# Idle products of TensorE with 512 bf16 columns instead of 128 f32 ones, and more of them in the first waits

## The chip, the cores and the metric

One Trainium2 chip, all 8 NeuronCores, one launch. The metric is the device time of the slowest core in microseconds (us). The batch of 64 graphs is split eight ways: every core computes the whole similarity matrix for itself and the two layers for its own 8 batch entries. No core waits for another.

## The reference

```python
def _layernorm(x, axis=-1, eps=1e-05): ...

def ada_gcn(xn, weight, bias):            # xn: 512 x 64 x 128, weight = adj
    x_norm = xn / maximum(norm(xn, axis=-1), 1e-12)
    mean_sim = einsum('nbl,mbl->nm', x_norm, x_norm) / B      # 512 x 512, over all 64 entries
    idx = top_k(mean_sim, k + 1)                              # k = 153
    A = where(mask, mean_sim, 0)
    An = dinv[:, None] * A * dinv[None, :]
    return einsum('sd,sbl->dbl', An, einsum('nbl,lo->nbo', xn, weight)) + bias

x = _layernorm(x + L0(x, adj, bias))
x = _layernorm(x + L1(x, adj, W_lang, W_grav, W_V, W_O, gate_logit, log_sigma))
```

x is 64 x 128 x 512, f32. L1 is a graph layer with two kernels (cosine and Gaussian) over the 128 nodes of each entry; it is not touched here.

## The kernel before

The program has three stages. `similarity` computes the 512 x 512 similarity over all 64 entries ("slices") of x. `graph_and_weights` finds the top 153 of each row and prepares products of weights. `layers` runs both layers on the core's own 8 entries, in two groups of four. The change is in `similarity` alone.

Work in `similarity` is ordered by hand. x comes in 12 chunks of 2, 2, 2, 2, 4, 4, 8, ... slices (`CHUNKS`), loaded by SyncE into `x_ring`, a ring of 32 slices. The scaled slices are handled in 33 units (`UNITS`), the first two of one slice and the others of two. For each chunk k a chain of norm steps runs over the engines:

- `square k` (ScalarE, L280) squares the chunk as soon as it has landed, and `one k` and its like (VectorE, L256) add the slices together.
- `reduce k` (TensorE, L361) sums over partitions with four products of 2, 4 or 8 columns. Each f32 product shows as two records, so a reduce of a small chunk is "x8".
- `root k` (ScalarE, L288) and `invert k` (VectorE, L320 and L324) make the inverse norms, written wide into `inv_wide`.
- `expand k` (TensorE, L369) transposes them into a bank: four transposes.

For each unit u, `scale u` (VectorE, L333) multiplies x by the expanded norms, `hi u` (ScalarE, L295) rounds to the f32r part, `lo u` (VectorE, L339) subtracts it, and `gram u` (TensorE, L380, L383, L388) adds the unit's nine products per slice to the banks of the similarity. `slots_free` lets at most 8 scaled slices be in flight.

Every engine works through its own list in order (`TENSOR_BEFORE`, `SCALAR_BEFORE`, `VECTOR_BEFORE`: what stands ahead of unit u). The beginning of each list is:

```python
TENSOR: reduce0 expand0 reduce1 expand1 reduce2 reduce3 expand2 | gram0 | gram1 | expand3 | gram2
SCALAR: square0 square1 root0 square2 root1 square3 | hi0 | root2 | hi1 | root3 square4 | hi2
VECTOR: one0 invert0 one1 one2 scale0 invert1 scale1 one3 scale2 invert2 | lo0 | lo1 | scale3 invert3 two4 | lo2 | scale4
```

Chunks 0 to 3 hold slices 0 to 7, so scale3 (unit 3, slices 4 and 5) needs expand2, and scale4 needs expand3.

Into the waits of TensorE's list `keep_warm` puts products that nobody reads: zeros times zeros into bank 5. `WARM[0]` of them run at the very start, behind the clearing of `idle_tile` by VectorE (L342), and `WARM[n + 1]` behind the n-th norm step ahead of unit 0: so `WARM[1]` stands behind reduce0, `WARM[3]` behind reduce1 and `WARM[5]` behind reduce2. The gram products write banks 0 to 5 later and begin with start=True.

Of the kernel before, what the change touches and what calls it, by code (L numbers as in the profile page):

```python
# [7 lines left out]
F32 = mybir.dt.float32  # L8
F32R = mybir.dt.float32r
BF16 = mybir.dt.bfloat16  # L10
# [3 lines left out]
P = 128  # L14
B, L, N = 64, 128, 512
# [39 lines left out]

HH = ((0, 1), (1, 3), (1, 2), (2, 3))
HH_DIRECT = (2, 3)
WARM = (13, 2, 0, 3, 0, 1, 0, 0)
LATER_LOADS_AFTER = len(CHUNKS) - 1


# [37 lines left out]
def tile_cols(t):  # L99
    return slice(t * P, (t + 1) * P)  # L100


def steps_before(order, pair):

    return [(step.rstrip("0123456789"), int(step.lstrip("abcdefghijklmnopqrstuvwxyz")))
            for step in order.get(pair, "").split()]
# [20 lines left out]
def gated_graph_block(nc, x, adj, bias, w_lang, w_grav, w_v, w_o_t, gate, log_sigma, x_own, out):  # L127


    with ExitStack() as whole:  # L130
# [13 lines left out]
        def later_loads(sp):  # L144
# [7 lines left out]
            for name, source in (("l", w_lang), ("g", w_grav), ("v", w_v), ("o", w_o_t)):  # L152
                sp.dma_start(raw[name][:], source.rearrange("(t p) d -> p t d", p=P)).then_inc(weights_in, 16)

        similarity(nc, sb, sem, c, banks, x, later_loads)
        kept = {name: (sb(name + "_hi", [P, NT, N], F32R), sb(name + "_lo", [P, NT, N], F32R))
                for name in ("graph", "ml", "mg", "vo")}
# [33 lines left out]
def similarity(nc, sb, sem, c, banks, x, later_loads):  # L191
# [3 lines left out]
    with ExitStack() as scope:  # L195
        def buf(name, shape, dt):
            return sb(name, shape, dt, scope)
# [1 line left out]
        x_ring = buf("x_ring", [P, RING_ROWS, N], F32)  # L199
        sq = buf("sq", [P, 2, ROWS_MAX, N], F32)  # L200
        idle = buf("idle", [P, 1], F32)
        idle_tile = buf("idle_tile", [P, P], F32)
        root = buf("root", [P, 2, NT, ROWS_MAX], F32)
        inv = buf("inv", [P, 2, NT, ROWS_MAX], F32)
        inv_wide = buf("inv_wide", [P, 2, NT, P], F32)
# [4 lines left out]
        def norm_bank(k):  # L210
            return banks[6 + k % 2]
# [9 lines left out]
        def ss(k):  # L221
            return sq[:, k % 2, 0, :]
# [7 lines left out]
        def units_until(row):  # L230

            return UNIT_OF[row - 1] + 1
# [10 lines left out]
        def fold_done(half, k):  # L243

            for done, order in ((folded_pool, pool_folds), (folded_here, vector_folds)):
                for n, (step, chunk) in enumerate(order):
                    if chunk == k and FOLD_HALF[step] == half:
                        return done, n + 1
# [10 lines left out]
        with nc.Block() as block:  # L259
            @block.sync  # L260
            def _(sp):
                for k, rows in enumerate(CHUNKS):
                    if FIRST_ROW[k + 1] > RING_ROWS:
                        sp.wait_ge(scaled, units_until(FIRST_ROW[k + 1] - RING_ROWS))
                    sp.dma_start(x_ring[:, ring_rows(FIRST_ROW[k], rows), :],
                                 x[FIRST_ROW[k]:FIRST_ROW[k] + rows].rearrange("b (p j) n -> (b p) j n", j=rows)
                                 ).then_inc(x_in[k], 16)
                    if k == LATER_LOADS_AFTER:
                        later_loads(sp)
# [82 lines left out]
            @block.tensor  # L352
            def _(pe):
                def reduce(k):

                    rows = CHUNKS[k]
                    pe.wait_ge(*fold_done(1, k))
                    if k >= 2:
                        pe.wait_ge(scaled, units_until(FIRST_ROW[k - 1]))
                    for t in range(NT):  # L360
                        last = nc.tensor.matmul(norm_bank(k)[:, t * rows:(t + 1) * rows], ss(k)[:, tile_cols(t)],  # L361
                                                c["rows"][rows][:], start=True, stop=True)
                    last.then_inc(reduced, 1)

                def expand(k):

                    pe.wait_ge(widened, k + 1)
                    for t in range(NT):
                        last = nc.tensor.transpose(norm_bank(k)[:, tile_cols(t)], inv_wide[:, k % 2, t, :],  # L369
                                                   c["ident"][:])  # L370
                    last.then_inc(expanded, 1)

                def gram(u):
                    pe.wait_ge(lo_ready, u + 1)
                    for n in range(FIRST_SLICE[u], FIRST_SLICE[u + 1]):
                        start, stop, s = n == 0, n == B - 1, n % SLICE_SLOTS
                        blocks = xn_hi[:, s, :].rearrange("p (m n) -> p m n", m=NT)
                        for t in range(NT):
                            left = xn_hi[:, s, tile_cols(t)]
                            nc.tensor.matmul(banks[t][:], left, xn_lo[:, s, :], start=start, stop=False,  # L380
                                             skip_group_check=True)
                            a, b = HH[t]
                            last = nc.tensor.matmul(hh(banks, t).rearrange("p (m n) -> p m n", n=P), left,  # L383
                                                    blocks[:, a:b + 1:b - a, :], start=start and t in (0, 2), stop=stop,
                                                    skip_group_check=True)
                            if t == 0:
                                a, b = HH_DIRECT
                                nc.tensor.matmul(banks[0][:, a * P:(b + 1) * P], left, xn_hi[:, s, a * P:(b + 1) * P],  # L388
                                                 start=False, stop=stop, skip_group_check=True)
                    last.then_inc(grams_done, 1)  # L390

                def keep_warm(products):
                    for _ in range(products):
                        nc.tensor.matmul(banks[5][:, 0:P], idle_tile[:], idle_tile[:], start=True, stop=True)

                pe.wait_ge(idle_filled, 1)
                keep_warm(WARM[0])
                pe.wait_ge(filled, FILLED)  # L400
                norms = {"reduce": reduce, "expand": expand}
                for u in range(UNITS_ALL):
                    for n, (step, k) in enumerate(steps_before(TENSOR_BEFORE, u)):
                        norms[step](k)
                        if u == 0:
                            keep_warm(WARM[n + 1])
                    gram(u)


def hh(banks, t):  # L410

    return banks[4 + t // 2][:, (t % 2) * 2 * P:(t % 2 + 1) * 2 * P]
# [1271 lines left out]
```

## Time and profile before

| | |
|---|---|
| median of 3 runs | 306.36 us (305.17 to 306.7) |
| the profiled execution, its own time | 307.02 us |
| span of its slowest core (core 1) | 305.3 us |
| spans of the eight cores | 299.9 to 305.3 us |
| TensorE busy on core 1 | 279.7 us (92%), 1502 products |
| VectorE busy on core 1 | 238.9 us (78%) |
| ScalarE busy on core 1 | 153.9 us (50%) |

A span runs from the first to the last instruction of a core. The profile shows busy time for each engine (PE is TensorE's products, PEld its weight loads, DVE VectorE, ACT ScalarE), the TensorE clock that was granted (1.00 is 2.4 GHz, 0.50 is 1.2 GHz), and, for an instruction, how long its engine sat idle before it and what released it.

### The profile page before, as it was taken

The page shows a single profiled execution, that of the slowest core. Times are in us where ns is not written, and L with a number is a line of the kernel's source. Part 1 is how long each engine was busy: PE and PEld are TensorE (multiplying, and loading weights), DVE is VectorE, ACT ScalarE, POOL GpSimd, SP SyncE. Part 2 cuts the span into 40 slices and gives each one's busy share as a digit, 9 for nine tenths or more (in the row PEclk, how much of TensorE's full clock was granted, in tenths as well). Part 3 has the DMA queues.
Part 4 walks back from the last instruction along what each step waited for, and adds up shares of the span by engine and source line. Part 5 has one row for each costly group of instructions (what it writes and reads, how often), then busy time and mean ns, then how long its engine had stood idle before and what let it go on. Part 6 is the DMA issues. An engine that isn't in the chain of part 4 may idle for free.

```text
span 305.3 us, 4095 instructions; the slowest of 8 cores (299.9 to 305.3 us)
## 1 busy us (share of the span) xinstructions
PE 279.7 (92%) x1502; PEld 235.5 (77%) x1502; DVE 238.9 (78%) x424; ACT 153.9 (50%) x253; POOL 47.1 (15%) x53
## 2 busy tenths in 40 slices
PE   7599999999999899999759598899999999999992
PEld 7498889887888688875658596486888988887870
DVE  1577999999999995907999949939797555577984
ACT  4453936747418232408574445524546343736874
POOL 3000000000000000006655207352000020121320
PEclk9758799999999999999967789999999999999997
DMA  8999604474699000005000000003100000000033
GB/s 199 302 319 324 232 2 130 181 243 131 221 297 306 18 2 0 2 0 137 1 0 3 0 3 2 1 0 81 59 0 0 2 0 1 2 0 1 0 140 137
DMA packets 7318, 26.56 MB, mean 87 GB/s; under 512 B 1024, under 2 KB 1152, under 8 KB 6272
## 3 DMA queue, kind: packets, MB, share of 16 engines
q1 hardware_dynamic: 7296, 26.28, 27.4%
q8 instruction: 12, 0.20, 0.3%
q14 instruction: 10, 0.08, 0.1%
HBM read 24.18 MB, written 2.10 MB: 86 GB/s over the span
## 4 chain that ended last, share of the span: by engine, by line
PE 33%; DVE 16%; issue 4%; ACT 1%; DVEq 0%; ACTq 0%
PE bank L1070 8%; PE bank L1068 8%; PE bank L1069 8%; DVE left L811 2%; DVE w_rows L817 1%; DVE work L712 1%; PE bank L539 1%; PE bank L572 1%; PE bank L571 1%; PE bank L573 1%; PE bank L1095 1%; DVE left L758 1%; PE bank L1076 1%; DVE top L800 1%; DVE above L753 1%
## 5 line engine op out<-in xcount | busy, mean ns | idle before, releaser
L380 PE MATMUL bank<-xn_lo,xn_hi 128*128 128x512 f32 x256 | 97.9, 412 | 1.5 <-DVE xn_lo L339 1.4
L383 PE MATMUL bank<-xn_hi 128*128 128x256 f32 x256 | 73.0, 285 | 0.0
L380 PEld LDWEIGHTS bank<-xn_lo,xn_hi 128*128 128x128 f32 x256 | 49.9, 195 | 10.9 <-DVE xn_lo L339 2.6
L295 ACT ACTIVATE xn_hi<-xn 128x1024 fp32r<-128x1024 f32 (+1 forms) x33 | 33.7, 1029 | 35.2 <-DVE xn L333 28.0
L383 PEld LDWEIGHTS bank<-xn_hi 128*128 128x128 f32 x256 | 50.0, 195 | 0.0
L333 DVE TENSOR_TENSOR xn<-x_ring,bank 128x1024 f32<-128x1024 f32 (+1 forms) x33 | 38.2, 1181 | 4.6 <-PE bank L369 4.6
L339 DVE TENSOR_TENSOR xn_lo<-xn,xn_hi 128x1024 fp32r<-128x1024 f32 (+1 forms) x33 | 38.6, 1186 | 1.6 <-ACT xn_hi L295 1.6
L256 DVE TENSOR_TENSOR sq<-sq 128x512 f32<-128x512 f32 (+2 forms) x26 | 31.5, 1218 | 7.7 <-ACT sq L280 7.6
L280 ACT ACTIVATE sq<-x_ring 128x2048 f32<-128x2048 f32 (+1 forms) x18 | 30.4, 1713 | 10.4 <-DMA x_ring<-in_x 6.9
L673 POOL TENSOR_TENSOR xw_lo<-raw_l,xw_hi 128x512 fp32r<-128x512 f32 x4 | 5.0, 1282 | 136.2 <-ACT xw_hi L586 136.2
L388 PE MATMUL bank<-xn_hi 128*128 128x256 f32 x64 | 18.5, 289 | 0.0
L1457 DVE TENSOR_TENSOR t_lo<-bank,t_hi 128x512 fp32r<-128x512 f32 x16 | 10.7, 682 | 6.6 <-ACT t_hi L1242 6.5
L361 PEld LDWEIGHTS bank<-rows,sq 128*128 128x128 f32 x96 | 13.4, 215 | 1.9 <-issue 0.9
L388 PEld LDWEIGHTS bank<-xn_hi 128*128 128x128 f32 x64 | 12.4, 194 | 2.9
L1242 ACT ACTIVATE t_hi<-bank 128x512 fp32r<-128x512 f32 x16 | 9.3, 593 | 10.3 <-PE bank L1070 10.2
L361 PE MATMUL bank<-rows,sq 128*128 128x8 f32 (+2 forms) x96 | 13.5, 265 | 0.7 <-DVE sq L256 0.7
L369 PE MATMUL bank<-ident,inv_wide 128*128 128x128 f32 x48 | 8.7, 311 | 4.9 <-DVE inv_wide L324 4.9
L539 PE MATMUL bank<-raw_o,raw_v 128*128 128x512 f32 x24 | 10.9, 596 | 0.5 <-PEq L259 0.5
L369 PEld LDWEIGHTS bank<-ident,inv_wide 128*128 128x128 f32 x48 | 6.3, 159 | 6.4 <-DVE inv_wide L324 6.1
L546 PE MATMUL bank<-xw_hi 128*128 128x512 f32 (+3 forms) x16 | 6.5, 409 | 4.9 <-ACT vo_hi L638 2.6
L1216 ACT ACTIVATE sd<-moments,eps 128x1 f32<-128x1 f32 x16 | 4.7, 295 | 12.4 <-DVE moments L1435 12.3
L637 ACT ACTIVATE full<-bank 128x128 f32<-128x128 f32 (+3 forms) x17 | 6.4, 374 | 7.8 <-PE bank L546 7.3
(272 smaller groups left out, 634.1 us busy)
## 6 DMA issues: line engine op xcount, KB each, us to landing
x_ring<-in_x SPq DMA_DIRECT2D x6, 2048.0 KB, 11.5
x_ring<-in_x SPq DMA_DIRECT2D x4, 512.0 KB, 7.6
x_ring<-in_x SPq DMA_DIRECT2D x2, 1024.0 KB, 14.3
x_sb<-in_x_own SPq DMA_DIRECT2D x8, 256.0 KB, 7.2
out<-raw_o SPq DMA_DIRECT2D x8, 256.0 KB, 2.1
raw_l<-in_L_gnn_W_lang SPq DMA_DIRECT2D x1, 1024.0 KB, 13.6
raw_g<-in_L_gnn_W_grav SPq DMA_DIRECT2D x1, 1024.0 KB, 16.6
raw_v<-in_L_gnn_W_V SPq DMA_DIRECT2D x1, 1024.0 KB, 19.1
```

Source lines behind the costliest of these rows:

```text
L256: engine.tensor_tensor(sq[:, k % 2, 0:half, :], sq[:, k % 2, 0:half, :], sq[:, k % 2, half:2 * half, :], ALU.add).then_inc(done, 1)
L280: nc.scalar.activation(sq[:, k % 2, first:last, :], x_ring[:, ring_rows(FIRST_ROW[k] + first, last - first), :], ACT.Square).then_inc(squa ...
L295: nc.scalar.activation(xn_hi[:, slots(u), :], xn[:, slots(u), :], ACT.Copy).then_inc(hi_ready, 1)
L333: nc.vector.tensor_tensor(xn[:, slots(u), :], x_ring[:, ring_rows(FIRST_SLICE[u], UNITS[u]), :], norm_bank(k)[:, None, :].to_broadcast([P, ...
L339: nc.vector.tensor_tensor(xn_lo[:, slots(u), :], xn[:, slots(u), :], xn_hi[:, slots(u), :].bitcast(F32), ALU.subtract).then_inc(lo_ready, 1)
L361: last = nc.tensor.matmul(norm_bank(k)[:, t * rows:(t + 1) * rows], ss(k)[:, tile_cols(t)], c["rows"][rows][:], start=True, stop=True)
L380: nc.tensor.matmul(banks[t][:], left, xn_lo[:, s, :], start=start, stop=False, skip_group_check=True)
L383: last = nc.tensor.matmul(hh(banks, t).rearrange("p (m n) -> p m n", n=P), left, blocks[:, a:b + 1:b - a, :], start=start and t in (0, 2), ...
L388: nc.tensor.matmul(banks[0][:, a * P:(b + 1) * P], left, xn_hi[:, s, a * P:(b + 1) * P], start=False, stop=stop, skip_group_check=True)
L1068: nc.tensor.matmul(out_ap, lh, rh, start=first, stop=False)
L1069: nc.tensor.matmul(out_ap, lh, rl, start=False, stop=False)
L1070: return nc.tensor.matmul(out_ap, ll, rh, start=False, stop=last)
```

## The change

The idle tile becomes a 128 x 512 tile of bf16 zeros; an idle product takes its first 128 columns as weights and all 512 as the moving operand, and writes the whole of bank 5. Before, weights and moving operand were the same 128 x 128 f32 tile. The numbers of idle products go from 13, 2, 3, 1 to 25, 5, 7, 3: 40 products instead of 19.

```diff
-WARM = (13, 2, 0, 3, 0, 1, 0, 0)
+WARM = (25, 5, 0, 7, 0, 3, 0, 0)
@@ similarity
-        idle_tile = buf("idle_tile", [P, P], F32)
+        idle_tile = buf("idle_tile", [P, N], BF16)
@@ keep_warm
-                        nc.tensor.matmul(banks[5][:, 0:P], idle_tile[:], idle_tile[:], start=True, stop=True)
+                        nc.tensor.matmul(banks[5][:], idle_tile[:, 0:P], idle_tile[:], start=True, stop=True)
```

## Rows read from the trace of the kernel before

**Rows 1.** The page, the span in 40 equal slices: busy tenths and granted clock.
```profile
DVE  1577999999999995907999949939797555577984
PEclk9758799999999999999967789999999999999997
```

**Rows 2.** The cores: span and mean granted clock.
```profile
core 1: 305.3 us, clock 0.937
core 2: 300.0 us, clock 0.955
...
core 6: 304.8 us, clock 0.937
```

**Rows 3.** Products of L383 on cores 1, 6, 2: ns min/median/max, first and last start.
```profile
L383 PE MATMUL bank<-xn_hi x256: 274/280/415, 20.3 to 136.7; 128*128 128x256 f32 x128
...
L383 PE MATMUL bank<-xn_hi x256: 273/281/416, 19.9 to 136.3; 128*128 128x256 f32 x128
...
L383 PE MATMUL bank<-xn_hi x256: 274/280/415, 18.4 to 133.7; 128*128 128x256 f32 x128
```

**Rows 4.** Busy time by stretch, core 1: PE, PEld, DVE, ACT, POOL, clock, DMA.
```profile
60.00:100.00 40.00, 39.05 (x236) 33.63 (x234) 39.36 (x38) 22.25 (x21) 0.00 (x0) 1.00 0.74 237
```

**Rows 5.** Order of time, VectorE, scale4 on cores 1, 6, 2: start, duration, idle before.
```profile
25.68 1.22 DVE L333 TENSOR_TENSOR xn<-x_ring,bank 128x1024 f32<-128x1024 f32 x1 [1.52 <-PE bank L369]
...
25.32 1.22 DVE L333 TENSOR_TENSOR xn<-x_ring,bank 128x1024 f32<-128x1024 f32 x1 [1.53 <-PE bank L369]
...
22.86 1.22 DVE L333 TENSOR_TENSOR xn<-x_ring,bank 128x1024 f32<-128x1024 f32 x1 [0.63 <-PE bank L369]
```

**Rows 6.** Order of time, core 1, the chain before the first gram.
```profile
6.41 1.02 PE L361 MATMUL bank<-rows,sq 128*128 128x2 f32 x8 [0.70 <-DVE sq L256]
...
8.84 0.66 PE L369 MATMUL bank<-ident,inv_wide 128*128 128x128 f32 x4 [0.85 <-DVE inv_wide L324]
...
11.34 1.06 ACT L280 ACTIVATE sq<-x_ring 128x1024 f32<-128x1024 f32 x1 [3.26 <-issue]
...
14.35 1.11 PE L369 MATMUL bank<-ident,inv_wide 128*128 128x128 f32 x4 [2.90 <-DVE inv_wide L324]
...
15.26 1.71 PE L361 MATMUL bank<-rows,sq 128*128 128x2 f32 x8
...
17.21 0.20 DVE L320 RECIPROCAL inv<-root 128x8 f32<-128x8 f32 x1 [0.49 <-ACT root L288]
...
20.09 1.22 DVE L333 TENSOR_TENSOR xn<-x_ring,bank 128x1024 f32<-128x1024 f32 x1 [1.01 <-PE bank L369]
```

**Rows 7.** Idle products of L396: core 1 from 1 to 4 us, core 6 to 7 us.
```profile
L396 PE MATMUL bank<-idle_tile x13: 411/421/582, 1.1 to 3.8; 128*128 128x128 f32 x13
...
L396 PE MATMUL bank<-idle_tile x26: 420/422/579, 1.1 to 6.6; 128*128 128x128 f32 x26
```

**Rows 8.** Busy time by stretch, core 1, around the changes of the clock.
```profile
11.00:12.00 1.00, 0.45 (x3) 0.16 (x1) 0.00 (x0) 0.66 (x1) 0.00 (x0) 0.50 0.95 356
...
24.00:25.00 1.00, 1.00 (x6) 0.86 (x5) 0.16 (x1) 0.83 (x1) 0.00 (x0) 0.70 1.22 410
...
31.00:32.00 1.00, 0.82 (x5) 0.82 (x6) 1.00 (x2) 1.00 (x1) 0.00 (x0) 0.71 0.99 311
```

**Rows 9.** 512-column products: core 1 in the chain that ended last, then core 0 in order of time.
```profile
196.35 0.23 PE bank L572
...
160.16 0.63 PE L546 MATMUL bank<-graph_hi,graph_lo 128*128 128x512 f32 x1
160.59 0.63 PE L546 MATMUL bank<-graph_hi 128*128 128x512 f32 x1
```

**Rows 10.** Order of time, core 1, the same product of two slices.
```profile
25.95 0.40 PE L380 MATMUL bank<-xn_lo,xn_hi 128*128 128x512 f32 x1
...
27.46 0.40 PE L380 MATMUL bank<-xn_lo,xn_hi 128*128 128x512 f32 x1
```

**Rows 11.** Order of time, core 6: ScalarE squares chunk 2.
```profile
9.68 1.06 ACT L280 ACTIVATE sq<-x_ring 128x1024 f32<-128x1024 f32 x1
```

## The prediction

> **What bounds the kernel now.** I read the list of cores first, since the slowest one is the metric. Their spans differ by more than 5 us although all do the same work, and the two slowest, 1 and 6, have the lowest mean clock [rows 2]. The slices of the page show the clock below full in two places: the first eighth of the span and again around 150 to 190 us [rows 1]. The change can only touch the first.
>
> Then I asked where a delay of the first 25 us goes. VectorE is nearly solid from there to beyond 100 us: 39.36 of 40 us [rows 4]. So what VectorE loses before its last early wait is never caught up. The reader can check it across cores: scale4 starts at 25.68, 25.32 and 22.86 us on cores 1, 6 and 2 [rows 5], and the last L383 product starts at 136.7, 136.3 and 133.7 [rows 3]. The difference is 111.0, 111.0 and 110.8: start-up delay arrives at the end of the similarity one for one. From there to the end of the span cores 1, 6 and 2 need 168.6, 168.5 and 166.3 us [rows 2, 3]; these other 2.3 us come with the clock's dips between 150 and 190 us, and they depend on how the dips fall on the work.
>
> On core 1 the delay itself is three waits of VectorE for TensorE or what hangs on it: 0.49 us ahead of invert2, 1.01 ahead of scale3 [rows 6] and 1.52 ahead of scale4 [rows 5], 3.0 together. All three lie where TensorE has half the clock: it fell at about 11 us and came back between 24 and 25 [rows 8]. Before it fell TensorE had only two idle products, then four transposes, a reduce of 2-column products and three more idle products; it came back after some 5 us of dense gram work. Core 1 had the full clock for the reduce of 1.02 us and the expand of 0.66 (rows at 6.41 and 8.84 us) [rows 6]; at half clock they take 1.71 and 1.11.
>
> **The clock at the start.** The granted clock reads 1.00 from time zero, but the durations say otherwise: the idle products take 421 ns on core 1 up to 4 us and 422 ns on core 6 up to their end at 7 us [rows 7], against a minimum of 275 later. So every core starts at half clock, and the starting burst raises it, on core 1 after some 3 us and on core 6 only at about 7. The Trainium skill ("TensorE: Matmul & The Clock Gate", What's actually happening) says that the default state is throttled and that activity releases it. By that rule the trace's durations, not its clock column, are right for the first microseconds; taking the column instead, 25 products would end at 1.1 + 25 x 0.23 = 6.9 us.
>
> **What the change costs.** No row shows a bf16 product. The nearest are f32r products of 512 columns: 0.23 us from start to start at full clock and 0.43 at half (160.16 to 160.59) [rows 9]. The old idle products come close: 12 steps from record to record in 2.7 us at half clock, two records to a product, 0.45 [rows 7]. So per product nothing changes, and the count rises from 19 to 40. From below, the row bounds the price by its 512 columns at 2.4 GHz, 0.21; from above I allow 0.28, the shortest record of the old kind. I take 0.23. Clearing 512 instead of 128 columns on VectorE may start the burst up to 0.5 us later (bound: a whole 128x512 pass is 0.69); I take nothing, as the burst is not what the chain waits for on core 1.
>
> Core 1: 25 products are 7 at 0.43 until about 4.1 us and 18 at 0.23, end 8.3 us. Reduce0 starts there and not at 6.41. Then 1.02 for reduce0, 5 x 0.23 for the idle products, end 10.5; expand0 to 11.1, reduce1 to 12.1, 7 x 0.23, end 13.7. Nobody misses this time, since chunk 2 is only squared at 11.34, root0 (9.5) stands before it, and expand1 can't start before 14.35 [rows 6]. That is the cover, 0.6 us of it; past it each microsecond delays scale1 and scale2.
>
> **What it saves.** TensorE now has idle or real products without a pause from 1.1 to 13.7 us, and I expect the clock to stay full. Core 1 then: expand1 14.35 to 15.0, reduce2 to 16.0, root2 and so invert2 wait for nothing (VectorE is ready at 16.7): minus 0.49. Three idle products 0.7, reduce3 to 17.7, expand2 to 18.4: scale3 could start at 20.09 - 1.01 - 0.49 = 18.6, no wait left. Gram0 and gram1 are two slices of 1.51 us at full clock [rows 10], 18.4 to 21.4, expand3 to 22.1, and VectorE is ready at 25.68 - 3.02 = 22.7. All 3.0 us are saved; VectorE is the next to be late, and it is busy without a gap from there.
>
> Core 6: its clock rises at 7, so the burst is 14 x 0.43 + 11 x 0.23, end 9.7. Reduce0 to 10.7, root0 10.9, and ScalarE squares chunk 2 only behind it: 10.9 instead of 9.68 [rows 11]. Five products, expand0 to 12.5, reduce1 to 13.5, seven products to 15.1, expand1 to 15.8, reduce2 16.8, three products 17.5, reduce3 18.5, expand2 19.2. Scale3 starts at 19.2; core 1 has 25.68 - 1.52 - 20.09 = 4.1 us from there to scale4, so scale4 at 23.3 instead of 25.32: 2.0 saved. Core 2, by the same sum, starts scale4 some 0.4 us later than before, at 300.4 in all, and is not the slowest.
>
> Spans: core 1 305.3 - 3.0 = 302.3, core 6 304.8 - 2.0 = 302.8. The profiled execution took 1.7 us more than its span, so 302.8 + 1.7 = 304.5; the runs' median lies 0.7 below that execution: 303.8. Which core meets a late rise and which the late dips is drawn anew in each execution; a core with core 1's data and an early rise would end at 302.3, and the 2.3 us of the late dips need not meet either. I take 303.5. With 0.28 a product core 6 loses 40 x 0.05 = 2.0 us again and gains nothing: 304.8 + 1.7 - 0.7 = 305.8. With 0.21 it gains 40 x 0.02 = 0.8 more: 303.0.
>
> **Rivals.**
>
> *The clock falls again before the first gram.* Between 13.7 and 18.4 us core 1 has two expands, two reduces and three idle products. Speaking for it: at 28.5 to 31.4 us the same kind of work, a reduce and a wait, cost core 1 the clock once more (0.71 in the slice from 31 us) [rows 8]. Against: the three products and eight transposes stand between. If it falls near 16 and stays down until the grams have raised it, three products cost 1.3 and reduce3 1.71: expand2 ends at 20.1 as now, grams run at half clock, and only about 0.6 us is left: 305.8; if it falls at 18, about 2 us are saved. The Trainium skill (same page, Part 4: PE-mode transpose) says that a transpose doesn't count as busy the same way, which would make this rival stronger: half the work in that gap are transposes. Chance 0.15.
>
> *The late dips get milder too*: if the slowest core's late part is 166.3 instead of 168.5, 301.3. Chance 0.07.
>
> *The change does nothing for the slowest core*: the clock falls around 11 us as before, or the gain is hidden behind a late chunk of x: 306.4. For it: these are still zeros, and the columns streamed per product by time are those of before. Chance 0.08.
>
> *Slower: the burst stands in the way.* If bf16 zeros don't raise the clock at all, 25 x 0.43 end at 11.9, reduce0 13.6, five products 15.7, expand0 16.8, reduce1 18.5, seven 21.5, expand1 22.6, reduce2 24.3, three 25.6, reduce3 27.3, expand2 28.4: scale3 is 8.3 us late on core 1, and even if the wait of 1.52 ahead of scale4 went, 6.8 would be left: 313. It decides from the point where expand2 ends after 20.1 us. Against: the f32 zeros did raise it [rows 7]. Chance 0.08.
>
> **Chances and range.** The forecast has 0.62, with its own range 302.3 to 305.0. About 0.5% (1.5 us) is what a measurement of this kernel can tell from no change. Faster: 0.62 + 0.07 + 0.06 of the first rival = 0.75. Same: 0.09 + 0.08 = 0.17. Slower: 0.08. The range goes from 301.3 (milder dips) to 306.0 (the first rival and the dear product) and leaves out no effect and slower, 0.16, and a little at the low end.
>
> **What the profile after would show.** L396 with 40 products, weights reloaded or not, the starting burst ending at 8 to 10 us; clock 1.00 from 5 to beyond 18 us on most cores; on core 1 no wait of VectorE for L369 before 26 us; scale4 at 22 to 23.5 us on all cores; the last L383 product at 133 to 134.5. Wrong would be: clock 0.50 anywhere between 12 and 24 us on the slowest core, or reduce0 later than 10 us. The prediction fails if the clock needs more than these products give, or if the late dips grow by what is saved here.

## The result and the profile after

The changed kernel takes 302.97 to 303.51 us (303.12, 303.27, 302.97 and 303.51), the kernel before on the same chip 306.4. In five further executions of the changed kernel (312.0 to 327.9 us) cores of one die or of both had a lower granted clock for a long stretch, and such executions are left out of the ratios. The ratio is 0.990, with an interval of 0.9872 to 0.9928. The prediction was 303.5.

The cores of the changed kernel, span and mean granted clock; those named before [rows 2] and the one that is now the slowest:

```profile
core 1: 300.7 us, clock 0.975
core 2: 298.3 us, clock 0.977
...
core 5: 301.4 us, clock 0.959
core 6: 298.9 us, clock 0.978
```

Core 1 is 4.6 us shorter than before and core 6 5.9; the slowest core is now core 5 with 301.4, 3.9 us below the slowest of before. The profiled execution took 303.12 us, again 1.7 more than its slowest span.

The page of the changed kernel, busy tenths of VectorE, granted clock, and the idle products:

```profile
DVE  1599999999999995617999869939797465577984
...
PEclk9998999999999999999958699999999999999997
...
L396 PE MATMUL bank<-idle_tile 128*128 128x512 bf16 x40 | 12.1, 463 | 1.3 <-DVE idle_tile L342 1.3
```

Each page is that of its kernel's slowest core. Of the dip of the clock in the first five slices [rows 1] an 8 is left: core 5's clock dips once at 27 to 31 us. The dip around 150 to 190 us is as deep as before.

Busy time by stretch on core 1 (PE, PEld, DVE, ACT, POOL, clock, DMA):

```profile
11.00:12.00 1.00, 1.00 (x10) 0.82 (x9) 1.00 (x3) 0.13 (x1) 0.00 (x0) 1.00 0.91 311
...
60.00:100.00 40.00, 38.67 (x233) 33.00 (x232) 39.37 (x38) 19.19 (x19) 0.00 (x0) 1.00 0.64 204
```

Where TensorE had stood at half clock and been busy 45% of the microsecond [rows 8], it is busy without a pause at full clock. In the dense stretch VectorE is as solid as before, 39.37 of 40 us [rows 4].

Core 1 in order of time (start, duration, engine, operation, idle time ahead where there was any):

```profile
1.26 7.90 PE L396 MATMUL bank<-idle_tile 128*128 128x512 bf16 x25 [1.26 <-DVE idle_tile L342]
...
9.00 0.95 PE L361 MATMUL bank<-rows,sq 128*128 128x2 f32 x8
...
9.81 1.24 PE L396 MATMUL bank<-idle_tile 128*128 128x512 bf16 x5
...
10.07 1.06 ACT L280 ACTIVATE sq<-x_ring 128x1024 f32<-128x1024 f32 x1
...
11.98 0.68 DVE L333 TENSOR_TENSOR xn<-x_ring,bank 128x512 f32<-128x512 f32 x1
...
17.51 1.22 DVE L333 TENSOR_TENSOR xn<-x_ring,bank 128x1024 f32<-128x1024 f32 x1
...
21.49 1.22 DVE L333 TENSOR_TENSOR xn<-x_ring,bank 128x1024 f32<-128x1024 f32 x1
```

Reduce0 starts at 9.00 us, 2.6 later than before [rows 6], and yet scale3 starts at 17.51, 2.6 earlier, and scale4 at 21.49, 4.2 earlier [rows 5]. Neither has an idle time in brackets: from 13.0 us on, behind a wait of 0.16 ahead of invert1, VectorE works without a gap. On the eight cores scale4 starts at 20.8 to 22.5 us (before: 22.9 to 25.7). The last idle product at half clock starts at 4.2 to 6.4 us, and from 7 us to at least 27 the clock is full on all of them.

The last product of L383 starts at 132.5 on core 1 and at 131.9 to 133.4 on all; from scale4 to it are 111.0 us on core 1, as before [rows 3, 5]. The gain at the start arrives at the end of the similarity one for one.

### The profile page after: what moved, and what is told of

Same layout as the page of the kernel before. It is cut to its first block, busy times and chain, and to the rows that moved or that the text cites. A ratio compares the mean times of both kernels' runs of the same rounds, so it can differ in the third digit from the quotient of the medians.

```text
span 301.4 us, 4099 instructions; the slowest of 8 cores (298.3 to 301.4 us)
## 1 busy us (share of the span) xinstructions
PE 280.1 (93%) x1504; PEld 229.7 (76%) x1504; DVE 238.7 (79%) x424; ACT 154.1 (51%) x253; POOL 47.2 (16%) x53
## 4 chain that ended last, share of the span: by engine, by line
PE 34%; DVE 16%; issue 4%; ACT 1%; DVEq 0%; ACTq 0%
PE bank L1070 8%; PE bank L1068 8%; PE bank L1069 8%; DVE left L811 2%; DVE w_rows L817 1%; DVE work L712 1%; PE bank L539 1%; PE bank L573 1%; PE bank L572 1%; PE bank L571 1%; PE bank L1095 1%; DVE left L758 1%; PE bank L1076 1%; DVE top L800 1%; DVE above L753 1%
## 5 line engine op out<-in xcount | busy, mean ns | idle before, releaser
L380 PE MATMUL bank<-xn_lo,xn_hi 128*128 128x512 f32 x256 | 96.0, 405 | 2.2 <-DVE xn_lo L339 2.1
L383 PE MATMUL bank<-xn_hi 128*128 128x256 f32 x256 | 72.0, 281 | 0.0
L380 PEld LDWEIGHTS bank<-xn_lo,xn_hi 128*128 128x128 f32 x256 | 48.7, 190 | 11.6 <-DVE xn_lo L339 3.6
L383 PEld LDWEIGHTS bank<-xn_hi 128*128 128x128 f32 x256 | 49.0, 191 | 0.0
L388 PE MATMUL bank<-xn_hi 128*128 128x256 f32 x64 | 18.3, 286 | 0.0
L388 PEld LDWEIGHTS bank<-xn_hi 128*128 128x128 f32 x64 | 12.2, 190 | 2.8
L396 PE MATMUL bank<-idle_tile 128*128 128x512 bf16 x40 | 12.1, 463 | 1.3 <-DVE idle_tile L342 1.3
L361 PEld LDWEIGHTS bank<-rows,sq 128*128 128x128 f32 x96 | 11.7, 191 | 1.5 <-DVE sq L256 0.7
L361 PE MATMUL bank<-rows,sq 128*128 128x8 f32 (+2 forms) x96 | 11.9, 249 | 0.0
L1216 ACT ACTIVATE sd<-moments,eps 128x1 f32<-128x1 f32 x16 | 4.8, 298 | 12.4 <-DVE moments L1435 12.2
L288 ACT ACTIVATE root<-bank 128x32 f32<-128x32 f32 (+2 forms) x12 | 2.2, 183 | 15.7 <-PE bank L361 15.7
## 6 DMA issues: line engine op xcount, KB each, us to landing
raw_v<-in_L_gnn_W_V SPq DMA_DIRECT2D x1, 1024.0 KB, 16.4
```

## The late part: what makes the other 2 us

The other part of the spread between cores lies behind the similarity. From the last L383 product to the end of the span a core of the changed kernel needs either 166.4 to 166.5 us (cores 2, 6, 7) or 167.7 to 168.4 (cores 0, 1, 3, 4, 5). The same two groups were there before (166.1 to 166.4, and 167.9 to 168.6 on cores 1, 5 and 6; cores 1, 6 and 2 are those of [rows 2, 3]). What the longer group loses, it does not lose by working at half clock: `rest`, the first instruction of VectorE's list shown below, starts 30.2 us behind the last L383 product on cores of either group (162.86 on core 0, 162.04 on core 2), though their dips differ. The time is lost behind it, where VectorE and GpSimd meet. On core 0 of the changed kernel, in order of time:

```profile
162.54 1.55 POOL L685 TENSOR_TENSOR mg_lo<-full,mg_hi 128x512 fp32r<-128x512 f32 x1 [2.68 <-ACT mg_hi L638]
162.86 1.26 DVE L779 TENSOR_SCALAR rest<-count 128x4 f32<-128x4 f32 x1
...
166.55 1.68 POOL L685 TENSOR_TENSOR mg_lo<-full,mg_hi 128x384 fp32r<-128x384 f32 x2 [2.46 <-ACT mg_hi L638]
167.16 0.40 DVE L789 TENSOR_TENSOR bad<-bad 128x4 f32<-128x4 f32 x1
167.68 0.80 DVE L807 TENSOR_TENSOR top<-top,past 128x8 f32<-128x8 f32 x4
```

And on core 2 of the same execution:

```profile
162.04 0.16 DVE L779 TENSOR_SCALAR rest<-count 128x4 f32<-128x4 f32 x1
162.83 1.29 POOL L685 TENSOR_TENSOR mg_lo<-full,mg_hi 128x512 fp32r<-128x512 f32 x1 [3.78 <-ACT mg_hi L638]
...
165.25 0.15 DVE L789 TENSOR_TENSOR bad<-bad 128x4 f32<-128x4 f32 x1
165.51 0.48 DVE L807 TENSOR_TENSOR top<-top,past 128x8 f32<-128x8 f32 x4
```

VectorE's `rest` has 4 elements in a row and takes 0.16 us. Where GpSimd's subtraction of `mg_lo` has begun before it, it takes 1.26 and ends with that subtraction (164.12 and 164.09). `bad` and `top` meet the second subtraction, 0.40 for 0.15 and 0.80 for 0.48. Together core 0 loses 1.10 + 0.25 + 0.32 = 1.67 us on the chain that chooses the last of the top 153, of the 1.8 to 1.9 by which its late part is longer than those of cores 2, 6 and 7. The core that comes to `rest` 0.8 us ahead of GpSimd loses nothing. In both kernels the stretched instructions stand on exactly the cores of the longer group. Which one it is depends on when GpSimd comes: `rest` (L779), the first `bad` right behind it (L781, 1.14 us instead of 0.17 on core 5 of the change), or `past` (L784), whose four instructions take 1.69 us together on core 1 of before, where core 2 has 0.64:

```profile
167.08 1.69 DVE L784 TENSOR_SCALAR past<-rank,rest 128x16 f32<-128x16 f32 x4
```

The Trainium skill ("SBUF — State Buffer", Who interferes with whom) says that VectorE and GpSimd share a pair of ports as an exclusive lock, held for a whole instruction; the trace agrees for `rest` and the subtraction of `mg_lo`, 1.26 us against 0.16.

The clock has a part in it all the same: it sets when GpSimd comes. The subtraction waits for a product of TensorE (through `mg_hi`, L638), and the two groups differ in how late TensorE is back at full clock. In the microsecond from 160 the clock reads 0.50 on cores 2, 6 and 7 and 0.72 to 1.00 on the five others. Cores 0 and 2:

```profile
160.00:161.00 1.00, 1.00 (x6) 0.84 (x5) 0.93 (x5) 0.00 (x0) 0.00 (x0) 1.00 0.03 8
...
160.00:161.00 1.00, 1.00 (x4) 0.78 (x3) 1.00 (x5) 0.00 (x0) 0.00 (x0) 0.50 0.00 0
```

On core 0 the subtraction comes 0.3 us ahead of `rest`, on core 2, with the longer dip, 0.8 us behind it and clear of the short instructions. All traces but e12's sort in this way: where a dip lasts until 0.6 us ahead of `rest` or beyond it, nothing is stretched (31 cores), and where the last dip ends 0.9 to 3.6 us ahead of it, one of the instructions is (68 cores); five cores of e10 and e11 have no dip there. No run moved the dips alone, so this link is read and not tested. So the prediction's reading, that the late 2.3 us come with the clock's dips, holds for where the dips lie; that a milder dip would give them back is put in doubt, and the last three experiments below test it.

## The experiments

All change the changed kernel. The ratios are to the kernel before on the same chip.

### Form or number

```diff
 e1_f32_many: the old tile and product, the new numbers
-        idle_tile = buf("idle_tile", [P, N], BF16)
+        idle_tile = buf("idle_tile", [P, P], F32)
-                        nc.tensor.matmul(banks[5][:], idle_tile[:, 0:P], idle_tile[:], start=True, stop=True)
+                        nc.tensor.matmul(banks[5][:, 0:P], idle_tile[:], idle_tile[:], start=True, stop=True)
 e2_bf16_few: the new tile and product, the old numbers
-WARM = (25, 5, 0, 7, 0, 3, 0, 0)
+WARM = (13, 2, 0, 3, 0, 1, 0, 0)
```

> The old tile (128 x 128 f32) with the new numbers 25, 5, 7, 3. Theory A, streamed columns: an f32 product of 128 columns keeps TensorE as long as a bf16 one of 512 (0.43 us at half clock, 0.22 at full in both traces), so only the number counts: clock full from 5 to beyond 24 us, scale4 at 20.8 to 22.5 us, time that of the changed kernel, about 303.2 us. Rival B, the form: wide bf16 products are what holds the clock; then it falls between 8 and 16 us as before, scale4 at 23 to 25.7, 305 to 306.4 us.

> The new tile (128 x 512 bf16) with the old numbers 13, 2, 3, 1. Theory A, streamed columns: like the kernel before, the clock falls at 8 to 11 us on every core, scale4 at 22.9 to 25.7, about 306.4 us. Rival B, the form: full clock through the first 24 us and about 303.2 us.

e1: 303.52 us, ratio 0.9895 (0.988 to 0.991). e2: 306.6 us, ratio 1.0 (0.9987 to 1.0013). The whole gain is in the numbers. The two products are alike for TensorE, and e1's on core 0 show why (ns min/median/max, two records to a product):

```profile
L396 PE MATMUL bank<-idle_tile x80: 274/275/581, 1.1 to 16.1; 128*128 128x128 f32 x80
```

The forty start between 1.1 and 16.1 us; the forty of bf16 with 512 columns run from 1.26 to 16.0 on core 1 of the change. And scale4 starts at 21.5 to 22.4 us on all cores, as in the change. In e2 the clock falls between 8.8 and 11.3 us on the cores, on core 1 at 10:

```profile
10.00:11.00 1.00, 0.92 (x5) 0.92 (x6) 0.63 (x2) 0.00 (x0) 0.00 (x0) 0.59 0.96 328
...
25.05 1.22 DVE L333 TENSOR_TENSOR xn<-x_ring,bank 128x1024 f32<-128x1024 f32 x1 [1.41 <-PE bank L369]
```

### Burst or waits

```diff
 e3_burst_only
-WARM = (25, 5, 0, 7, 0, 3, 0, 0)
+WARM = (25, 2, 0, 3, 0, 1, 0, 0)
 e4_waits_only
+WARM = (13, 5, 0, 7, 0, 3, 0, 0)
```

> The new tile, 25 products in the starting burst, but 2, 3, 1 in the later waits. Theory A: the burst carries the clock to about 9 us; the later waits are too thin and it falls between 11 and 17 us on most cores, so a part of the gain only: scale4 of the slowest core near 24.8, 305.4 us. Rival C, the burst is all that matters: full clock to the first gram, 303.2 us or less, as fewer products stand in the chain.

> The new tile, 13 products at the start and 5, 7, 3 in the later waits. Theory A: between the end of the burst (5.7 to 6.6 us) and the first reduce TensorE is idle for up to 1.7 us, so the clock falls at 8 to 11 us on some cores and not on others; once down, 5, 7 and 3 products at 0.43 us make the chain longer than before. Slowest core's scale4 near 25.9, 306 to 306.8 us, with a wide spread over cores. Rival D, the waits are all that matters: 303.2 us or less, since reduce0 starts up to 3 us earlier.

e3: 305.67 us, 0.9969 (0.9957 to 0.9981). e4: 305.42 us, 0.9955 (0.9932 to 0.9979), with single executions from 302.3 to 307.8; the ratio is without the two longest, 307.3 (the profiled one) and 307.8, and flatters e4 a little. Neither half gives the whole gain, and e4's 305.42 is less than the 306 to 306.8 expected of it. In e3 the clock rises on time and falls later than before, between 11.4 and 16.9 us on seven cores. Core 4 of e3:

```profile
12.00:13.00 1.00, 1.00 (x8) 0.54 (x7) 0.81 (x3) 0.48 (x2) 0.00 (x0) 0.83 1.05 320
13.00:14.00 1.00, 1.00 (x5) 0.55 (x4) 1.00 (x3) 1.00 (x2) 0.00 (x0) 0.50 1.06 311
...
24.33 1.22 DVE L333 TENSOR_TENSOR xn<-x_ring,bank 128x1024 f32<-128x1024 f32 x1 [1.26 <-PE bank L369]
```

e4 is the more instructive one. Three cores keep the clock and start scale4 at 19.8 to 21.0 us, two of them earlier than any core of the change, as their reduce0 starts at 6.3 to 7.4 us and not at 8.3 to 9.5. The five others lose it, at 8.2 to 16.4 us. On core 1 the short burst leaves TensorE ahead of its data, and it sits idle:

```profile
12.00:13.00 1.00, 0.32 (x2) 0.00 (x0) 0.44 (x1) 0.84 (x3) 0.00 (x0) 1.00 0.94 373
13.00:14.00 1.00, 0.00 (x0) 0.00 (x0) 0.97 (x4) 0.93 (x2) 0.00 (x0) 1.00 1.15 401
14.00:15.00 1.00, 0.52 (x4) 0.51 (x4) 1.00 (x3) 0.51 (x1) 0.00 (x0) 0.87 0.83 254
...
26.24 1.22 DVE L333 TENSOR_TENSOR xn<-x_ring,bank 128x1024 f32<-128x1024 f32 x1 [1.38 <-PE bank L369]
```

The engine is nearly idle from 12.3 to 14.5, the clock goes to half just after work has come back, and the core pays for it until 26.24. So the long burst seems to have a second use beside raising the clock: it moves TensorE's work later, against the data, and closes the later gap. That is read from the cores; no run separates it.

### Fewer columns, and none at all

```diff
 e5_bf16_narrow: the new numbers, 128 columns of bf16
-                        nc.tensor.matmul(banks[5][:], idle_tile[:, 0:P], idle_tile[:], start=True, stop=True)
+                        nc.tensor.matmul(banks[5][:, 0:P], idle_tile[:, 0:P], idle_tile[:, 0:P], start=True, stop=True)
 e7_none
-WARM = (25, 5, 0, 7, 0, 3, 0, 0)
+WARM = (0,) * 8
```

> The new numbers 25, 5, 7, 3, but each idle product has 128 bf16 columns instead of 512. Theory A, streamed columns: a product keeps TensorE for about 0.11 us at half clock, the burst ends at 4 us with a quarter of the columns, so the clock is not raised or falls again by 10 us, and comes back only with the grams: scale4 of the slowest core 24.5 to 26 us, 305.5 to 306.8 us. Rival E, the number of products decides: full clock through the first 24 us, 303.2 us.

> No idle products at all. Theory A: the clock stays at half until the grams have raised it (20 to 25 us), but no product stands in the chain: reduce0 starts at 6 to 7.4 us, scale3 near 19, scale4 of the slowest core 25.1 to 25.6 us; the old numbers bought next to nothing, 305.6 to 306.4 us. Rival G, the 19 products of the kernel before were already worth their place: 308 us or more.

e5: 306.35 us, 0.9997 (0.9982 to 1.0013). e7: 306.87 us, 0.9999 (0.9982 to 1.0017). Forty thin products do no more than none, and none does no worse than the 19 of before: those were worth nothing. Core 4 of e7 shows a trap:

```profile
L361 PEld LDWEIGHTS bank<-rows,sq x32: 287/333/338, 7.4 to 17.7; 128*128 128x128 f32 x32
...
12.00:16.00 4.00, 3.03 (x15) 2.94 (x16) 2.98 (x6) 1.67 (x3) 0.00 (x0) 1.00 1.03 342
...
24.67 1.22 DVE L333 TENSOR_TENSOR xn<-x_ring,bank 128x1024 f32<-128x1024 f32 x1 [1.49 <-PE bank L369]
```

The clock column reads 1.00, but a weight load takes 333 ns, where the same loads of L361 take 186 to 192 on core 1 of the change. It is so on all eight cores of e7: they stand at half clock from the start until the dense work of the grams has raised it, and the column reads 1.00 all the while.

### The price of the burst, and how long it must be

```diff
 e6_burst_40
-WARM = (25, 5, 0, 7, 0, 3, 0, 0)
+WARM = (40, 5, 0, 7, 0, 3, 0, 0)
 e8_burst_18
+WARM = (18, 5, 0, 7, 0, 3, 0, 0)
 e9_early_respread
+WARM = (18, 5, 0, 11, 0, 4, 0, 0)
```

> 40 instead of 25 products in the starting burst, later waits as in the changed kernel. Theory C, the burst stands ahead of reduce0 and its cover was nearly used up: 15 more products of 0.22 us make reduce0 3.2 us later, the clock stays full, scale4 of the slowest core goes from 22.5 to about 25.5 us: 306.2 us. Rival F, the norm chain has room since x lands late: 303.2 to 304 us.

> 18 products in the burst, 5, 7, 3 in the waits. Theory A: reduce0 starts 1.5 us earlier than with 25; cores that keep the clock reach scale4 at 20 to 21.5 us, but on some the clock falls between 10 and 17 us, and one such core sets the time: slowest scale4 between 23 and 25, 303.5 to 305.5 us, with a wider spread of runs. Rival H, the cover of the later waits suffices and only the delay of the burst is saved: 302.0 us.

> 18, 5, 11, 4 instead of 25, 5, 7, 3: the same 38 to 40 products, but seven fewer ahead of reduce0 and four more in the wait for chunk 2. Theory A: the burst delays reduce0 less, and the two cores that lost the clock near 15 us in the run with 18, 5, 7, 3 keep it: scale4 at 20 to 22.5 us on all cores, the slowest set by when chunk 2 lands, 302.3 to 303.2 us. Rival H, a burst of 18 is too short whatever follows: some core loses the clock by 10 us and the time is 304 us or more.

e6: 306.4 us, 0.9997 (0.9982 to 1.0012). The 15 products more push reduce0 to 11.2 to 12.2 us, and scale4 to 23.7 to 24.7, 2.2 to 2.9 later than in the change, though the clock stays full. Core 3 of e6:

```profile
1.26 11.07 PE L396 MATMUL bank<-idle_tile 128*128 128x512 bf16 x40 [1.26 <-DVE idle_tile L342]
...
12.17 0.95 PE L361 MATMUL bank<-rows,sq 128*128 128x2 f32 x8
```

15 products at 0.215 us are 3.2, and the time rose by 3.2 from 303.2, scale4 by somewhat less: past the cover nearly all of each product is paid, and 15 too many cost as much as the change gains.

e8: 0.9903 (0.987 to 0.9935), from executions of 302.0 to 305.75. The profiled one, whose rows follow, took 307.2 and is not in the ratio, which flatters e8 too. The six cores that kept the clock start scale4 at 19.8 to 21.0, but cores 5 and 7 lost it; core 7, idle from 12 to 14:

```profile
12.00:13.00 1.00, 0.00 (x0) 0.00 (x0) 0.83 (x2) 0.85 (x3) 0.00 (x0) 1.00 0.82 303
...
14.00:15.00 1.00, 0.88 (x6) 0.68 (x6) 1.00 (x3) 0.12 (x1) 0.00 (x0) 0.82 0.99 336
...
25.98 1.22 DVE L333 TENSOR_TENSOR xn<-x_ring,bank 128x1024 f32<-128x1024 f32 x1 [1.51 <-PE bank L369]
```

e9 puts five of the seven products taken from the burst into the two later waits. Every core kept the clock, scale4 starts at 20.2 to 21.8 (core 7: 21.82), about 0.7 us before the change, and the time is 303.3 us, 0.9899 (0.9878 to 0.9921), just above the 302.3 to 303.2 expected and not to be told from the change. Its slowest core has a late part of 168.8.

### The late part: the clock or GpSimd

```diff
 e10_late_idle: 36 idle products, on a free bank, in TensorE's late waits
+LATE_AFTER = {3: 11, 4: 8}
+LATE_BAD, LATE_DEGREE = 13, 4
+                if n in LATE_AFTER:
+                    keep_warm(LATE_AFTER[n])
...
+                    keep_warm(LATE_DEGREE)
...
+                    keep_warm(LATE_BAD)
                     pe.wait_ge(bad_ready, 1)
 e11_both: e10, with the numbers of e9 at the start
 e12_pool_later: GpSimd's last kind of product waits for VectorE's chain
+                if (kind, t) == ("mg", NT - 1):
+                    pool.wait_ge(past_ready, NT)
```

> The changed kernel with 36 more idle products in the stage behind the similarity, into bank 3: 11 behind ml2, 8 behind ml1, 13 ahead of the wait for bad_ready, 4 ahead of the first degrees. Theory I, the dips between 145 and 180 us cost the slowest core the difference between 168.4 and 166.3 us behind its last gram: clock full there, every core's late part 166.3 or less, 301.1 us. Rival J, VectorE sets the pace there and the products only stand in the chain: 303.2 us or more.

> Both together: 18, 5, 11, 4 at the start and the 36 late products. If theories A and I hold, the slowest core has scale4 at 22 us and a late part of 166.3: 300.5 us. If the rivals hold, 303 us or more.

> The changed kernel with one more wait on GpSimd: its subtraction for the product mg3 waits until VectorE has made past (four short instructions behind rest and bad), so it can't be running when VectorE reaches them. Theory K: on five cores of the changed kernel one of VectorE's short instructions (rest, bad) lasts 1.14 to 1.27 us instead of 0.16 exactly while that subtraction of 1.3 to 1.6 us runs, and a second meeting costs up to 0.7 us and 0.3 us more; cores without it need 166.4 us behind the last gram, the others 167.7 to 168.4. With the wait, every core has rest and bad at 0.15 to 0.17 us and a late part of 166.4 us: 301.3 us. Rival I, the clock's dips set the late part, or the wait only moves the stall: 168.3 us on the slowest core, 303.2 us. Rival L, the later subtraction holds up the products behind it: above 303.5 us.

e10: 303.48 us, 0.9908 (0.9877 to 0.994), no gain over the change. It held the clock through on core 2, and on cores 5 and 6 but for one dip from about 170 us (0.96 over the stretch below). Core 2 of e10, a stretch of 40 us:

```profile
145.00:185.00 40.00, 33.59 (x217) 26.58 (x219) 35.08 (x93) 23.23 (x62) 17.32 (x15) 1.00 0.01 2
```

The same stretch on core 2 of the change:

```profile
145.00:185.00 40.00, 30.60 (x183) 27.08 (x182) 35.15 (x97) 23.12 (x62) 17.68 (x15) 0.87 0.01 2
```

Clock 1.00 instead of 0.87 over 40 us, and core 2's late part is 167.1 us instead of 166.4. With the clock's dips gone nothing was won; if work at half clock made the 2 us, cores 2, 5 and 6 of e10 would be the quickest. They need 167.0 to 167.2, more than cores 4 and 7 of the same execution (166.6 and 166.4) that kept their dips, and less than cores 0, 1 and 3 (168.1 to 168.2). And `rest` takes 1.25 or 1.26 us on cores 0, 1 and 3 and 0.15 to 0.17 on the five others.

Why 167.0 to 167.2 and not 166.4? On these three cores TensorE is not slowed, so GpSimd's subtraction comes earlier still, some 2.4 us ahead of `rest`, and meets the pair of instructions before it, `left`: 1.92 or 1.93 us for two, where core 4 of e10 has 1.29. Core 2 of e10 (its line numbers are 11 higher):

```profile
160.89 1.30 POOL L696 TENSOR_TENSOR mg_lo<-full,mg_hi 128x512 fp32r<-128x512 f32 x1 [1.27 <-ACT mg_hi L649]
...
161.42 1.92 DVE L769 SCALAR_TENSOR_TENSOR left<-above,work 128x512 f32<-128x512 f32 x2
```

e11 (302.89 us, 0.9889, 0.9866 to 0.9913) sorts in the same way: `rest` of 1.25 or 1.26 and a late part of 168.1 to 168.5 on cores 0, 4, 6 and 7, `rest` of 0.15 to 0.17 and 166.1 to 167.2 on cores 1, 2, 3 and 5. In the four executions of before, the change, e10 and e11, 32 cores in all, there is no exception: one of `rest`, `bad` and `past` is stretched by a microsecond on every core above 167.6, and on none below. The same holds on all 108 cores of the case's traces whose clock reads 1.00 from 60 to 100 us: 68 with a stretched instruction need 167.7 to 168.9 us, 40 without one 166.1 to 167.2.

e12 was to show it by taking the meeting away. In each of its eight executions four to eight cores had a lower granted clock; in the profiled one it was cores 0 to 3, with 0.81 over 60 to 100 us and spans of 308.1 to 308.5 us. So its total (310.2 to 312.0 us) doesn't give the price of the wait, and whether the wait itself brings that clock about stays open. The other four cores can be read:

```profile
core 4: 298.3 us, clock 0.976
core 5: 299.7 us, clock 0.971
```

Cores 6 and 7 have 298.0 and 298.1. The change had 301.0, 301.4, 298.9 and 299.5 on these four. Over all executions of e12, 19 of the 20 cores with a mean clock above 0.95 have spans of 298.0 to 299.7 us and one 301.1; of the 32 in the four executions of the change 18 are above 299.7. Core 4 of e12, which belonged to the longer group in the change (the line numbers are two higher):

```profile
161.86 0.16 DVE L781 TENSOR_SCALAR rest<-count 128x4 f32<-128x4 f32 x1
...
162.92 1.29 POOL L687 TENSOR_TENSOR mg_lo<-full,mg_hi 128x512 fp32r<-128x512 f32 x1 [4.06 <-DVE past L786]
...
165.07 0.14 DVE L791 TENSOR_TENSOR bad<-bad 128x4 f32<-128x4 f32 x1
165.33 0.48 DVE L809 TENSOR_TENSOR top<-top,past 128x8 f32<-128x8 f32 x4
```

`rest` and `bad` take 0.14 to 0.17 us on all eight cores of e12, and the late parts of cores 4 to 7 are 166.1 to 167.1, where the change had two above 168. The 167.1 is core 5, which still meets the second subtraction, in `top`:

```profile
166.25 1.26 DVE L809 TENSOR_TENSOR top<-top,past 128x8 f32<-128x8 f32 x4
...
166.46 1.73 POOL L687 TENSOR_TENSOR mg_lo<-full,mg_hi 128x384 fp32r<-128x384 f32 x2 [1.33 <-ACT mg_hi L638]
```

Core 5 also parts the two causes: its clock has the dips of the longer group (full again 3.1 us ahead of `rest`), but the wait kept the subtraction away from `rest`, and of the 1.7 us and more only the 0.7 of `top` is left. So the longer late part goes with the meeting of the two engines, and goes away on the cores where it was taken away; the dips, by the reading above, only decide whether they meet. What e12 is worth in the time of the slowest core stays open.

## Why the prediction was right

**What bounds the kernel.** VectorE's loss before its last early wait reaches the end of the similarity one for one. Right: 111.0 us from scale4 to the last L383 product on core 1 in both kernels, and cores 2 and 6 of the change have 111.1 and 111.0. e6 shows it with the other sign: scale4 2.2 to 2.9 us later, and the last L383 product 111.0 to 111.1 us behind it on every core. In the change that product starts at 131.9 to 133.4 us, predicted 133 to 134.5: a little too late.

**The start at half clock.** Right. The prediction took the durations and not the clock column. On core 5 of the change (ns min/median/max, first and last start, the first 5.5 us and then to 9):

```profile
L396 PE MATMUL bank<-idle_tile x10: 610/634/634, 1.3 to 5.1; 128*128 128x512 bf16 x10
...
L396 PE MATMUL bank<-idle_tile x13: 379/379/634, 5.5 to 8.8; 128*128 128x512 bf16 x13
```

Ten products of 634 ns are 0.42 apart; from 5.5 us on most take 379. How far apart they are at full clock the five products of the wait on core 1 show: 1.24 us in all, less the 0.38 of the last, by four, is 0.215. e7 shows the other side of it, a core that never left half clock under a column that reads 1.00.

**The price of a product.** Right in size: 0.43 at half clock was taken and 0.42 came; 0.23 at full clock was taken and 0.215 came. That nothing changes per product from the old form is what e1 shows. The two bounds were too wide: the prediction let 0.28 or 0.21 count for all 40 products, though by its own count 14 of core 6's run at half clock, at a price that was not in doubt.

**The burst.** Right to within 0.9 us: reduce0 on core 1 at 9.00 instead of 8.3, on core 6 at 8.9 instead of 9.7. The two misses come from one thing, how late the clock rises, and that was drawn anew: core 1 did not keep its early rise of before. The clearing of the tile cost 0.14 us (burst from 1.26 instead of 1.12), of the 0.5 allowed.

**What it saves.** The three waits of 0.49, 1.01 and 1.52 us on core 1 are gone, as predicted. Scale4 comes at 21.49 where the sum had 22.7. The saving was 4.2 instead of 3.0 because the sum held the first part fixed: it had expand1 wait for chunk 2, squared at 11.34 [rows 6], and in this execution chunk 2 was squared at 10.07, so scale0 started at 11.98 instead of 13.04, 1.1 us earlier. The latest scale4, on core 3, came at 22.5 and that of the slowest core at 22.0; 22 to 23.5 was predicted for all cores, and six came earlier. On core 6 the sum had 23.3 and it came at 21.36. It had added up TensorE's steps from reduce0 at 9.7 to the end of expand2 at 19.2, 9.5 us; they took 8.5, from 8.86 to 17.34, since each group of products starts some 0.1 to 0.2 us before the last of the group ahead has ended. With that, scale3 (17.38) stood behind VectorE's own work and not behind TensorE. Core 2 was the plain miss: by the same sum it was to lose 0.4 us, and it gained 2.1 at scale4 (20.79 for 22.86). Its burst ended 1.4 us earlier than the sum's 9.7, and its steps overlapped like core 6's.

**The range.** 303.5 took its last step from 303.8 by the draw of late rises and dips. The profiled execution came out at 303.12, 1.4 us below the 304.5 worked out for it. The saving was larger than the sum, so the hit in the time is in part an offset: the two cores worked out gained 4.6 and 5.9 us of span (sums: 3.0 and 2.0), and core 5, which the prediction didn't work out, which met GpSimd's subtraction and whose clock dips once more at 27 to 31 us, took the slowest place at 301.4. Core 6's gain is 4.0 at scale4 and 2.0 in the late part, where it left the longer group.

**Where it was wrong.** The prediction said that the late 2.3 us between cores come with the clock's dips between 150 and 190 us and depend on how the dips fall on the work. The second half holds, as far as the traces show: where they lie goes with whether GpSimd meets VectorE's short instructions. The first half, taken as a cost, failed, and with it the rival that milder dips give 166.3: e10 filled the dips on three cores and they needed 167.0 to 167.2; `rest`, `bad` and `past`, stretched by GpSimd's subtraction, mark the longer group on every core; e12 removed the meeting, and with it the longer group, on the four cores that can be read. The error did not move the predicted time, since the term was left as it was. The two slowest cores of before did have the lowest mean clock [rows 2]: they alone dip again at 31 to 35 us, and over 145 to 185 us they have 0.79, the others 0.83 to 0.88. But core 5 of before, of the longer group too, has the 0.83 of core 2 of the shorter: how much of the clock is missing doesn't sort the groups.

**The rivals.** The clock falling again before the first gram (305.8) did not happen in the change, but it is what e3, e4 and e8 do on some cores; 305.67 and 305.42 are the times of the first two. Whether transposes count for the clock was not separated by any run. "The change does nothing" (306.4) is what e2 and e5 measured. The slower rival's condition, that bf16 zeros don't raise the clock, is refuted by the product lengths. That a burst can stand in the way at full clock too is what e6 measured, at 40 products: 306.4, so it takes some 15 products more than the change has to lose the gain.

## What to carry to other kernels

Where idle products keep TensorE's clock, neither their number nor their type alone tells what they are worth: here forty of 0.22 us held it in f32 and in bf16, and forty with a quarter of the columns did not. Fill every gap up to the first dense work, and look at which wait the burst is hidden behind: too few are worth as little as none (e7, e2), and 15 too many cost all of the gain (e6). Take the clock at the start from durations, since the column can read 1.00 over a core at half clock. Before a spread between cores is put down to the clock, look for one short instruction that takes eight times its usual length on the slow cores alone, and at what the engine beside it is doing; then ask what sets the moment at which the two meet, which here went with the clock again.

## What the runs showed of the hardware that was not expected

- A product of f32 with 128 columns and one of bf16 with 512 columns hold TensorE equally long (0.43 us at half clock, 0.22 at full) and keep the clock alike (0.9895 and 0.990).
- On five cores of e5 and all eight of e7 the clock column reads 1.00 up to 20 us while weight loads take 333 ns, the length at half clock.
- The clock fell at 14.8 us on core 1 of e4 and at about 15 on core 7 of e8, each time when work was back after some 2 us of a near idle TensorE (12.3 to 14.5, 12 to 14).
- A VectorE instruction of 4 elements in a row took 1.26 us instead of 0.16 while one of GpSimd ran, and GpSimd's took 1.55 instead of 1.29.
- The same GpSimd subtraction cost its core about 0.7, 1.7 to 1.9 or 0 us by whether it met `left`, one of `rest`, `bad` and `past`, or none, which went with where TensorE's clock was at half speed just before.
